# The product with WV by heads, on alternating halves of the array's columns

**Profile.** One profiled execution on the slowest core, in us unless ns is written; L12 is line 12 of the kernel. 1 busy time (PEld: TensorE's weight loads), 2 busy tenths in 40 slices (PEclk: granted clock), 3 DMA queues, 4 the chain that ended last, 5 costly groups with the idle time before them and its releaser, 6 DMA issues.

```text
span 918.6 us, 16003 instructions
## 1 busy us (share of the span) xinstructions
PE 899.7 (98%) x5978; PEld 842.7 (92%) x5978; DVE 526.5 (57%) x1068; ACT 441.3 (48%) x999; POOL 126.3 (14%) x51
## 2 busy tenths in 40 slices
PE   6999999999999999999999999999999999999988
PEld 5899999999999999999999999999999998888988
DVE  7655555555555555565556555655555555778885
ACT  5544544444444544454445444544454444555552
POOL 6600030002100130004000400040000002380000
PEclk9999999999999999999999999999999999999999
DMA  7100020002000100010002000100004001130000
GB/s 243 74 1 1 1 72 1 1 1 73 0 0 0 71 0 0 0 71 0 0 0 71 0 0 0 39 32 0 0 0 138 1 1 47 58 116 1 2 1 24
DMA packets 14193, 26.17 MB, mean 28 GB/s; under 512 B 2760, under 2 KB 12240, under 8 KB 13136
## 3 DMA queue, kind: packets, MB, share of 16 engines
q1 hardware_dynamic: 11504, 25.18, 7.9%
q10 hardware_dynamic: 2656, 0.53, 0.3%
HBM read 25.18 MB, written 0.52 MB: 28 GB/s over the span
## 4 chain that ended last, share of the span: by engine, by line
PE 93%; DVE 5%; ACT 1%; issue 1%; DMA 0%; DVEq 0%
PE ps L1046 31%; PE ps L1139 21%; PE ps L1141 11%; PE ps L1031 10%; PE ps L966 7%; PE ps L1037 3%; PE ps L1061 3%; PE ps L1021 2%; PE ps L1054 2%; PE ps L1263 1%; PE ps L1341 1%; DVE heads L881 1%; PE ps L1277 1%; DVE xn L657 1%; DVE fp L813 1%
## 5 line engine op out<-in xcount | busy, mean ns | idle before, releaser
L1046 PE MATMUL ps<-ctxT,qp 128*128 128x400 f32 (+1 forms) x1536 | 334.0, 358 | 0.2
L1139 PE MATMUL ps<-ctxs,probsT 128*128 (+2 forms) x832 | 309.5, 409 | 0.0
L1046 PEld LDWEIGHTS ps<-ctxT,qp 128*128 128x128 f32 x1536 | 264.2, 189 | 4.8 <-DVE ctxT L699 1.9
L1141 PE MATMUL ps<-ctxs,probsT 128*128 (+2 forms) x832 | 231.9, 279 | 0.0
L706 DVE TENSOR_TENSOR probsT<-ps,probsT 128x512 fp32r<-128x512 f32 (+1 forms) x256 | 150.2, 588 | 126.6 <-ACT probsT L456 125.5
L1139 PEld LDWEIGHTS ps<-ctxs,probsT 128*128 128x128 f32 (+1 forms) x832 | 156.6, 188 | 29.3
L456 ACT ACTIVATE probsT<-ps 128x512 fp32r<-128x512 f32 (+1 forms) x256 | 132.0, 516 | 86.9 <-PE ps L1031 86.1
L1141 PEld LDWEIGHTS ps<-ctxs,probsT 128*128 128x128 f32 (+1 forms) x832 | 157.3, 189 | 0.0
L1031 PE MATMUL ps<-ident,probs 128*128 128x128 f32 (+1 forms) x832 | 132.8, 273 | 2.2 <-issue 1.2
L1031 PEld LDWEIGHTS ps<-ident,probs 128*128 128x128 f32 (+1 forms) x832 | 102.1, 140 | 11.9 <-issue 1.8
L466 ACT ACTIVATE probs<-ps,negmax 128x1200 f32<-128x1200 f32 x64 | 80.8, 1262 | 61.1 <-DVE negmax L727 61.1
(11 more groups left out here) (101 smaller groups left out, 936.4 us busy)
## 6 DMA issues: line engine op xcount, KB each, us to landing
raw<-in_ctx_dram SPq DMA_DIRECT2D x8, 1536.0 KB
WKs<-in_L_xattn_WK_dram SPq DMA_DIRECT2D x4, 256.0 KB, 5.1
WQs<-in_L_xattn_WQ_dram SPq DMA_DIRECT2D x4, 256.0 KB, 6.1
WVs<-in_L_xattn_WV_dram SPq DMA_DIRECT2D x1, 1024.0 KB, 11.9
nat<-in_L_attn_q_w_dram SPq DMA_DIRECT2D x1, 1024.0 KB, 5.4
nat<-in_L_attn_k_w_dram SPq DMA_DIRECT2D x1, 1024.0 KB, 8.0
nat<-in_L_attn_v_w_dram SPq DMA_DIRECT2D x1, 1024.0 KB, 10.3
WOs<-in_L_xattn_WO_dram SPq DMA_DIRECT2D x1, 1024.0 KB, 5.1
```

The source lines that it names most:

```text
L1046: ins = pe.matmul(ps[:, SC + n, 0:w], qp[:, a, k, :], ctxT[:, c, k, n * CW:n * CW + w], start=(r == 0), stop=(r == len(order) - 1))
L1139: pe.matmul(ps[:, ACC, :], probsT[0:r, 0, j, :], ctxs[0:r, b % 2, j, :, :].rearrange("p a d -> p (a d)"), start=(j == 0), stop=False)
L1141: ins = pe.matmul(ps[:, ACC, 0:D], probsT[0:r, 1, j, :], ctxs[0:r, b % 2, j, 0, :], start=False, stop=(j == NJ - 1))
```

**Old kernel.**

- time of three executions: 921.55 us (919.49 to 922.68)
- profiled execution: span from first to last instruction: 918.6 us
- PE, TensorE matmuls: 899.7 us busy, 98%, 5978 instructions
- PEld, weight loads: 842.7 us, 92%, 5978 instructions
- DVE: 526.5 us, 57%
- ACT: 441.3 us, 48%
- POOL: 126.3 us, 14%
- mean granted TensorE clock: 0.998 of full speed
- share of L1061 (`by_wv`) in the chain that ended last: 3%

**Computes.**

```python
q = (Q @ WQ).reshape(N, ql, HEADS, DK)          # N=8, ql=64, HEADS=16, DK=64, Q of width 256
k = (K @ WK).reshape(N, kl, HEADS, DK)          # K = V = context, kl=1601
v = (V @ WV).reshape(N, kl, HEADS, DV)
compat = jnp.einsum('nqhk,nlhk->nhql', q, k) / math.sqrt(DK)
weights = jax.nn.softmax(compat, axis=3)
attn = jnp.einsum('nhqk,nkhv->nqhv', weights, v).reshape(N, ql, HEADS * DV)
return attn @ WO + bO
```

**Modification.** The 128 x 128 product becomes two 64 x 64 ones, one for each head, and the two alternate within the loop over the two parts of the contraction. Each writes the diagonal block that the copies read.

```diff
                 pe.wait_ge(ot_copied, g + 1)
                 for k in range(KD):
-                    ins = pe.matmul(ps[:, MISC, 0:P], WVs[:, k, t * P:(t + 1) * P], oT[:, k, :],
-                                    start=(k == 0), stop=(k == KD - 1))
+                    for e in range(2):
+                        lo = e * DH
+                        ins = pe.matmul(ps[lo:lo + DH, MISC, lo:lo + DH], WVs[:, k, t * P + lo:t * P + lo + DH],
+                                        oT[:, k, lo:lo + DH], start=(k == 0), stop=(k == KD - 1))
                 ins.then_inc(vp_filled, 1)
```

**Estimate beforehand.** The prediction took TensorE to bound the kernel. The product with WV would take 0.28 us instead of 0.45 us, saving 0.17 us times 64, 10.9 us, giving 911.0 us, range 905.5 to 919.5 us.

**After the run.** Run time went up by 1.0%.

The changed kernel takes 930.93 us (929.09 to 931.11, four runs) beside 921.35 us (919.49 to 922.68, four runs) before: ratio 1.0101, 95% interval 1.0088 to 1.0114. It became slower by 9.6 us, or 0.15 us in each of the 64 steps. The forecast was 911.0 us.

The account below looks back on a forecast made before the run.

Parts of the forecast that it names:

- What bounds the kernel: TensorE, matmuls busy 98% of the span; the product with WV, 0.45 us 64 times, puts about 29 us on the path.
- Halved columns alone gain nothing: In the product with WV, eight instructions of 64 streamed columns would cost about 0.45 us again, like four of 128.
- The halves work at once: In the product, all 0.22 us of one half could hide under the other; estimated 0.28 us, allowing for imperfect overlap.
- The sum: Product with WV at 0.28 us instead of 0.45 us: 0.17 us saved, times 64 is 10.9 us, reaching the end.
- The way to the other side: Eight weight loads and dispatches at 64 ns make the product 0.51 us, kernel 925.5 us; slower by over 0.3% got 0.07.

**Why the prediction was wrong.**

The forecast was 911.0 us, faster than before; the kernel took 930.93 us, 1.0101 times the time before (1.0088 to 1.0114).

**The main cause.** The kernel's TensorE work uses the whole array in these 64 steps, and the changed product uses its halves. Going from the one to the other and back costs about 0.37 us, with the product or with an idle matmul in between. The halves save only 0.22 us inside the product, where its 0.45 us become about 0.23 us. The difference, 0.15 us a step, 64 times, is the 9.6 us. The number that shows it by itself: one idle matmul of 64 weight columns on a half of the array, added to the kernel before, cost 31.1 us (0.49 us a step), and the same matmul with 128 weight columns on the whole array 14.2 us (0.22 us a step). And with the changed product cut in two places, so that it goes to the halves twice a step with the same instructions, the kernel took 962.82 us; 23 us of the 31.9 us added stand in the chain as the second pair of changes.

In the trace the cost is on both sides of the product. The weight loads, which otherwise run ahead of the matmuls, do not start before the way in is clear: the load lane is idle for 0.24 us on average before each of 63 products (15.4 us in all, put down to "issue", which means that the profile shows nothing that was waited for). Behind the product the first matmul on the whole array takes 0.43 us of the chain where it took 0.23 us. Narrow weights alone do not do this: behind a transpose with 65 columns of weights, which is more than a half, that matmul kept its 0.23 us in the kernel before. That the array is emptied between the two is an inference from these gaps. The Trainium skill, "TensorEngine Tiling (Array Packing)", section "Key Properties", says that "Mode switching requires drain", and that a change of tile alone does not; the runs agree with both halves of that sentence, the first at 0.37 us, the second as the kernel took 931.78 us with one half after the other and 930.93 us with the halves alternating.

**What bounds the kernel** (TensorE, with the product's 0.45 us on the path in each step): this held. PE was busy for 10.6 us more, and the kernel took 9.6 us more.

**Halved columns alone gain nothing** (eight instructions would again be 0.45 us, since streamed columns set an instruction's time): the sum held for weights of 64 columns, 57 ns each on one half. The reason did not carry over to 128 columns of weights. It came from transposes with 65 streamed columns (0.12 us for two), which do have 128 columns of weights, but their loads are shorter:

```profile
L1021 PEld LDWEIGHTS ps<-ident,raw 65*128 65x128 f32 x16 | 2.3, 143 | 0.3
L1061 PEld LDWEIGHTS ps<-oT,WVs 128*128 128x128 f32 x256 | 37.2, 190 | 0.6 <-ACT oT L480 0.6
```

In these rows of the kernel before, one load of such a transpose takes 143 ns and one of the product 190 ns. Eight matmul instructions with 128 columns of weights and 64 streamed took 0.84 us, 105 ns each, and made the kernel 947.79 us. That the shorter load is what lets the transposes go faster fits these figures and was not tested by itself.

**The halves work at once** (all of one half's 0.22 us could hide): this held, and fully; the forecast's 0.28 us for the product had even left 0.06 us for imperfect overlap. With the upper head left out, half of the product, the kernel took 930.37 us, only 0.6 us less than with it. The forecast had every second call change the half; in the product every call does.

**The sum** (0.28 us in place of 0.45 us, 10.9 us saved; from 921.55 us that gives 910.7 us, and 911.0 us was forecast): this is the step that failed. It priced the inside of the product and had no term for the way in and out, which measured 0.37 us a step, 24 us in all. The evidence was the self-attention scores (L1263), a run of 64 matmul instructions on halves, with 6 us between one way in and one way out. There the gain of its three switches between halves, 0.39 us each, was plain, and what the ends cost was lost in the sum. The load lane of the kernel before has a sign of it at the end of that run (L966 is the next product on the whole array):

```profile
830.18 0.46 PEld L1263 LDWEIGHTS ps<-q,kT 128*64 128x64 f32 x4
830.81 0.76 PEld L966 LDWEIGHTS ps<-wp,xnT 128*128 128x128 f32 x4 [0.17 <-issue]
```

Idle time of the same kind and size, 0.17 us put down to "issue", stands before the changed product where it follows full transposes. In the scores it is on the way back to the whole array, before the product on the way to the halves. The row is a hint, and what the way costs was measured only by the runs with the idle matmul and with the product in two places.

**The way to the other side** (eight loads and dispatches too slow, 64 ns each, 925.5 us): the direction was that of the result, the mechanism was not. No row had shown the 64 ns, and the runs showed less: in the changed kernel the eight loads start 25 ns apart on average and the eight matmuls 33 ns apart.

**What to carry to other kernels.**

Working on halves of the array's columns pays by the length of the run between two full-array instructions. Here a round trip cost 0.37 us, so a product whose halves save 0.22 us loses. By these figures two such products behind one another would win 0.07 us, an estimate that no run tested. When a gain is read from a long run of such work, look at the two ends of that run in the load lane as well, and count how often the change would have them. A float32 matmul with 64 streamed columns was hardly cheaper than one with 128 behind 128 columns of weights, so streaming fewer columns alone is no gain there. A transpose is no evidence for a matmul: its loads were shorter.

**What the runs showed of the hardware.**

- A float32 matmul instruction with 128 columns of weights cost 105 to 111 ns with 64 streamed columns, beside 112 ns with 128. With 64 columns of weights on one half it cost 57 ns. Two transposes with 128 columns of weights and 65 streamed took 0.12 us; their loads lasted 143 ns and the product's 190 ns.
- With both halves using all 128 rows, their matmuls started in pairs, and the pairs followed one another at the distance of single matmuls on one half, about 0.06 us. Eight instructions on two halves took the 0.45 us of four on one.
- Changing from one half to the other cost nothing that could be measured: one switch or three, 931.78 us and 930.93 us.
- The way from the whole array to halves and back cost 0.36 to 0.37 us by three routes: the changed kernel's balance (0.15 us lost and 0.22 us saved), the added idle matmul (0.49 us less 0.11 us for its two instructions), and the chain with the product in two places (1.17 us less 0.81 us).
- Weights of 65 columns between full-array instructions left the load lane busy and the next matmul at its 0.23 us.
